# Down weights in quarters, later turnings and later loads in a layer of attention and experts

**Profiler page.** How to read it: one execution, slowest core, us unless ns; L and a number is a source line. 1 busy time by engine, 2 the same in 40 slices (tenths; PEclk the granted TensorE clock), 3 DMA queues, 4 the chain that set the end, 5 groups by cost and what they waited for, 6 DMA issues and landing times.

```text
span 2903.0 us, 44222 instructions; the slowest of 8 cores (2833.4 to 2903.0 us)
## 1 busy us (share of the span) xinstructions
PE 2487.8 (86%) x16033; PEld 1350.0 (47%) x16033; DVE 971.2 (33%) x1792; ACT 672.0 (23%) x1105; POOL 449.1 (15%) x606
## 2 busy tenths in 40 slices
PE   3999889999988894997897887968969789779987
PEld 1444345555544442444563654636536465334433
DVE  3655688888766320120111101111111011101035
ACT  1330077777666210101010110101101111000000
POOL 3000100000000040002321332213223132111011
PEclk8999999999999897998898997989979899889998
DMA  9422391110011199759296592884948839999546
GB/s 200 131 67 40 81 268 46 38 38 16 23 38 70 41 216 236 128 204 181 58 186 135 109 187 68 164 156 81 195 102 152 153 82 192 192 170 189 134 155 250
DMA packets 118165, 375.29 MB, mean 129 GB/s; under 512 B 39876, under 2 KB 42180, under 8 KB 103108
## 3 DMA queue, kind: packets, MB, share of 16 engines
q0 software_dynamic: 88464, 219.32, 44.3%
q1 hardware_dynamic: 19704, 81.83, 8.2%
q10 hardware_dynamic: 9792, 71.31, 6.4%
HBM read 679.56 MB, written 94.37 MB: 267 GB/s over the span
## 4 chain that ended last, share of the span: by engine, by line
PE 65%; DMA 15%; another core or an unknown queue 7%; issue 5%; DVE 4%; ACT 2%; DVEq 1%; POOL 1%; SPq 0%; ACTq 0%; POOLq 0%
PE psum L1041 24%; PE psum L1068 16%; DMA arena<-routed_dn 10%; PE psum L389 4%; PE psum L598 4%; PE psum L553 3%; PE psum L533 3%; PE psum L568 2%; PE psum L358 2%; PE psum L370 2%; DVE arena L672 1%; DMA arena<-accs 1%; DMA arena<-x_tm 1%; DMA out_tm<-arena 1%
## 5 line engine op out<-in xcount | busy, mean ns | idle before, releaser
L1041 PE MATMUL psum<-arena 128*128 128x384 bf16 (+2 forms) x6336 | 1039.1, 325 | 57.7 <-issue 57.6
L1041 PEld LDWEIGHTS psum<-arena 128*128 128x128 bf16 x6336 | 625.3, 99 | 451.5 <-issue 78.4
L1068 PE MATMUL psum<-arena 128*128 128x512 bf16 x2288 | 540.0, 395 | 178.3 <-DMA arena<-routed_dn 152.6
L1068 PEld LDWEIGHTS psum<-arena 128*128 128x128 bf16 x2288 | 229.2, 100 | 483.5 <-issue 238.8
L1187 DVE TENSOR_TENSOR arena<-arena,psum 128x384 bf16<-128x384 bf16 (+2 forms) x198 | 106.8, 539 | 1029.9 <-PE psum L1041 919.5
L992 ACT ACTIVATE arena<-psum 128x384 bf16<-128x384 f32 (+2 forms) x198 | 94.9, 479 | 1384.3 <-PE psum L1041 1263.5
L672 DVE TENSOR_REDUCE arena<-psum 128x1 f32<-128x512 f32 (+1 forms) x608 | 371.0, 643 | 89.2 <-PE psum L536 45.9
L775 ACT ACTIVATE arena<-psum 128x512 bf16<-128x512 f32 x512 | 299.5, 597 | 118.9 <-PE psum L568 88.0
L1206 DVE COPY arena<-psum 128x512 f32<-128x512 f32 x144 | 99.6, 691 | 436.3 <-PE psum L1068 436.3
L533 PE MATMUL psum<-arena 128*128 128x512 bf16 (+1 forms) x608 | 220.1, 372 | 16.1 <-DVE arena L672 15.8
L553 PE MATMUL psum<-arena 128*128 128x512 bf16 x576 | 220.8, 383 | 8.1 <-ACT arena L775 7.3
(11 more groups left out here) (147 smaller groups left out, 1548.1 us busy)
## 6 DMA issues: line engine op xcount, KB each, us to landing
arena<-routed_gu POOLq DMA_DIRECT2D x176, 512.0 KB, 26.6
arena<-routed_dn POOLq DMA_DIRECT2D x88, 512.0 KB, 52.3
ys<-arena ACTq DMA_DIRECT2D x36, 1024.0 KB
arena<-x_tm SPq DMA_DIRECT2D x24, 1024.0 KB, 6.1
arena<-shared_gu POOLq DMA_DIRECT2D x44, 512.0 KB, 32.3
xs<-arena SPq DMA_DIRECT2D x1, 18432.0 KB, 106.6
arena<-xs SPq DMA_DIRECT2D x36, 512.0 KB, 15.5
arena<-shared_dn POOLq DMA_DIRECT2D x22, 512.0 KB, 75.3
```

Of the source, the lines that this page charges most:

```text
L1041: m = pe.matmul(PS(2 * (n % 2) + k, 0, w), ring[j % RING][:, f * 128:(f + 1) * 128], rhs, start=(f == 0), stop=(f == 15))
L1068: m = pe.matmul(PS(4 + n % 3), hid[:, c, b * 128:(b + 1) * 128], ring[j % RING][:, q * 512:(q + 1) * 512], start=(c == 0), stop=(c == NCH ...
```

**Timings so far.**

- time, median of 3 (lowest to highest): 2918.77 us (2904.97 to 2991.91)
- profiled execution: time: 2904.59 us
- profiled execution: span of the slowest core (7), of the fastest (1): 2903.0 us, 2833.4 us
- TensorE matmul busy: 2487.8 us (86%)
- VectorE, ScalarE, GpSimd busy: 971.2, 672.0, 449.1 us
- DMA moved: 375.29 MB, mean 129 GB/s
- gate and up matmuls (L1041): 1039.1 us busy
- down matmuls (L1068): 540.0 us busy, 178.3 us idle before them
- chain that ended last: PE 65%, DMA 15%, DMA of `routed_dn` alone 10%

**Task.**

```python
x = x + attention(layernorm(x))          # q, k, v with biases, rotary positions, causal
h = layernorm(x)
scores = softmax(h @ W_g)
top, idx = top_k(scores, 2)              # combine holds top at idx, 0 elsewhere
gate = silu(einsum('td,edh->teh', h, Wg))
up = einsum('td,edh->teh', h, Wu)
out = einsum('teh,ehd->ted', gate * up, Wd)
routed = einsum('ted,te->td', out, combine)
shared = silu(h @ Ws_gate) * (h @ Ws_up) @ Ws_down
x = x + routed + shared
```

**Change tried.**

- Down weights are laid out by quarters of the output's columns: 12 strips instead of 11, each with four (the third of a quarter with three) 128x512 blocks. Routed passes go through the quarters in the outer loop and the token blocks in the inner one. A down strip's slot is given back when its quarter is done in routed passes.
- Results of routed passes are stored by quarters of 128x512 f32 through eight buffers instead of two of 128x2048.
- During the first shared pass, the six half transposes for the next tile come one by one after the last 6 of the 22 pieces; before, they came one after each chunk (of two pieces) from the sixth on.
- In the last shared pass, the sums are held in seven buffers (`yst` and five in free slots of the ring). Two are loaded from chunk 4 on, five after the gate and up products, the eighth block's after the second block's store; two combines are made ahead of the first adds, and each further one is two blocks ahead.
- In stage one, query weights wait for the value product of tiles 2 and 5 (`s_v` 3 and 6); the table of own positions, the masks and the rows of ones are loaded behind token tile 9, and SyncE's queue waits for the clearing of `kT` only there; the second bias row goes by ScalarE's queue; ScalarE makes the first token copy one step sooner.

```diff
@@ -18,6 +18,10 @@
 HID = 1408
 NCH = 11
 FT = 16
+
+
+NDN = 12
+NST = 2 * NCH + NDN
 EPS = 1e-5
 NEG = -30000.0
 
...
@@ -217,16 +221,9 @@
         sp.dma_start(out=x_in[1], in_=dx[128:256, :]).then_inc(s_x[1], 16)
         for t in range(3):
             sp.dma_start(out=tab[t], in_=dtab[t]).then_inc(s_tab[t], 16)
-        sp.dma_start(out=tab_own, in_=dtabo).then_inc(s_tabo, 16)
-        sp.dma_start(out=maskS, in_=dmaskS).then_inc(s_mask, 16)
-        sp.dma_start(out=maskT, in_=dmaskT).then_inc(s_mask, 16)
-        sp.wait_ge(s_bs, 1)
-        sp.dma_start(out=brow[1:2, 0:1024], in_=blo).then_inc(s_brow[0], 16)
         sp.wait_ge(s_bs, 2)
         sp.dma_start(out=brow[1:2, 1024:3072], in_=blo_q).then_inc(s_brow[1], 16)
         sp.dma_start(out=x_in[2], in_=dx[256:384, :]).then_inc(s_x[2], 16)
-        sp.wait_ge(s_kz, 1)
-        sp.dma_start(out=kT[64:66, :, :], in_=dones.rearrange("a (h t) -> a h t", t=T)).then_inc(s_one2, 16)
         for t in range(3, 17):
             if t < 16:
                 sp.wait_ge(s_xn, t - 2)
@@ -234,12 +231,21 @@
             if t >= 4:
                 sp.wait_ge(s_kf, t - 3)
                 sp.dma_start(out=tab[(t - 1) % 3], in_=dtab[t - 1]).then_inc(s_tab[(t - 1) % 3], 16)
+            if t == 9:
+
+                sp.dma_start(out=tab_own, in_=dtabo).then_inc(s_tabo, 16)
+                sp.dma_start(out=maskS, in_=dmaskS).then_inc(s_mask, 16)
+                sp.dma_start(out=maskT, in_=dmaskT).then_inc(s_mask, 16)
+                sp.wait_ge(s_kz, 1)
+                sp.dma_start(out=kT[64:66, :, :], in_=dones.rearrange("a (h t) -> a h t", t=T)).then_inc(s_one2, 16)
     def one_pool():
         for i in range(4):
             pool.dma_start(out=Wk[:, i * 2048:(i + 1) * 2048], in_=dWk[i]).then_inc(s_wk[i], 16)
         for i in range(4):
             pool.dma_start(out=Wv[:, i * 2048:(i + 1) * 2048], in_=dWv[i]).then_inc(s_wv, 16)
         for c in range(2):
+
+            pool.wait_ge(s_v, 3 + 3 * c)
             if c == 1:
                 pool.wait_ge(s_brow[1], 16)
             for i in range(4):
@@ -255,14 +261,19 @@
 
     def one_act():
         load_act_set(6)
+        act.wait_ge(s_bs, 1)
+        act.dma_start(out=brow[1:2, 0:1024], in_=blo).then_inc(s_brow[0], 16)
         act.wait_ge(s_const, 16)
         for j in range(18):
+            if j == 1:
+                act.wait_ge(s_xt, 1)
+                act.copy(out=xT(0), in_=psum[:, 0:1024].bitcast(BF16)).then_inc(s_xe, 1)
             if j < 16:
                 act.wait_ge(s_mv, j + 1)
                 act.activation(out=lnv[j % 4], in_=mv[j % 4][:, 1:2], func=AF.Ln, bias=EPS)
                 act.drain()
                 act.activation(out=rstd[j % 4], in_=lnv[j % 4], func=AF.Exp, scale=-0.5).then_inc(s_rstd, 1)
-            if 1 <= j < 17:
+            if 2 <= j < 17:
                 t = j - 1
                 act.wait_ge(s_xt, t + 1)
                 if t % 2 == 1 and t >= 5:
@@ -837,6 +848,11 @@
     gy = [M.view(o, 0, 128, E, F32) for o in (O_X, O_X + 8192, O_X + 16384, 194816)]
 
     xrow = [M.view(O_X + 4096 * r if r < 6 else 194816 + 4096 * (r - 6), 0, 128, E, BF16) for r in range(8)]
+
+    yq = [M.view(178432 + 2048 * r, 0, 128, 512, F32) for r in range(8)]
+
+    FREE = (NST * (NU - 1) + 2 * NCH + NDN) % RING
+    fin = [yst[0], yst[1]] + [M.view(R_W + 4096 * ((FREE + 2 * r) % RING), 0, 128, E, F32) for r in range(5)] + [yst[1]]
     rt = [M.view(209152 + 256 * r, 0, 128, 64, F32) for r in range(11)]
 
     def is_shared(u):
@@ -857,11 +873,15 @@
     def first_place(u):
         return TILE[u] * S0 if TILE[u] < NEXP else OV0 + (TILE[u] - NEXP) * SD
 
-    def halves_beside(u, c):
-
-        if u + 1 < NU and 5 <= c < 5 + HALF[u + 2] - HALF[u + 1]:
-            return [c - 5]
-        return []
+    def halves_beside(u, c, i):
+
+
+        nx = HALF[u + 2] - HALF[u + 1] if u + 1 < NU else 0
+        if is_shared(u):
+            k = 2 * c + i - (2 * NCH - nx)
+        else:
+            k = c - 5
+        return [k] if 0 <= k < nx else []
 
     def strip_here(i):
 
...
@@ -891,28 +914,43 @@
 
     def strip_freed(i):
 
-        u, k = i // 33, i % 33
+        u, k = i // NST, i % NST
         if k < 22:
             return (s_u if k % 2 else s_g), ITEM[u] + (k // 2 + 1) * len(pieces(u))
-        return s_dn, 4 * BLK[u + 1]
+        if is_shared(u):
+            return s_dn, 4 * BLK[u + 1]
+        return s_dn, 4 * BLK[u] + ((k - 22) // 3 + 1) * (places(u) // 128)
+
+
+    Q0, QN = 4 * BLK[1], 4 * BLK[NU - 1] - 4 * BLK[1]
+
+    def quarters_stored(engine):
+        for r in range(8):
+            engine.wait_ge(s_sq[r], 16 * ((QN + 7 - r) // 8))
 
     gu_bound = pool.to_reg(NEXP * 22 * 128 - 1)
-    dn_bound = pool.to_reg(NEXP * NCH * 128 - 1)
+    dn_bound = pool.to_reg(NEXP * NDN * 128 - 1)
+
+    def filled(k):
+
+        return 1536 if k >= 22 and k % 3 == 0 else E
 
     def strips_pool(lo, hi):
         for i in range(lo, hi):
-            u, k, r = i // 33, i % 33, i % RING
+            u, k, r = i // NST, i % NST, i % RING
             if i >= RING:
                 pool.wait_ge(*strip_freed(i - RING))
             if is_shared(u):
                 v = 0 if u == 0 else 1
                 rows = dSGU[v, k // 2, k % 2] if k < 22 else dSDN[v, k - 22]
-                pool.dma_start(out=ring[r], in_=rows).then_inc(s_f[r], 16)
+                w = filled(k)
+                pool.dma_start(out=ring[r][:, 0:w], in_=rows[:, 0:w]).then_inc(s_f[r], 16)
             elif TILE[u] < NEXP:
                 e = TILE[u]
                 rows = (dRGU[(e * 22 + k) * 128:(e * 22 + k + 1) * 128, :] if k < 22 else
-                        dRDN[(e * NCH + k - 22) * 128:(e * NCH + k - 21) * 128, :])
-                pool.dma_start(out=ring[r], in_=rows).then_inc(s_f[r], 16)
+                        dRDN[(e * NDN + k - 22) * 128:(e * NDN + k - 21) * 128, :])
+                w = filled(k)
+                pool.dma_start(out=ring[r][:, 0:w], in_=rows[:, 0:w]).then_inc(s_f[r], 16)
             else:
                 j = TILE[u] - NEXP
                 table, idx, k0, bound = (dRGU, idx_gu, k, gu_bound) if k < 22 else (dRDN, idx_dn, k - 22, dn_bound)
...
@@ -932,12 +970,10 @@
                 pool.indirect_dma_start(
                     out=dxs, out_offset=bass.IndirectOffsetOnAxis(ap=sl[:, p:p + 1], axis=0),
                     in_=xrow[p], in_offset=None).then_inc(s_sc, 16)
-        strips_pool(RING, 33 * NU)
-
-        last = BLK[NU - 1]
+        strips_pool(RING, NST * NU)
+
         pool.wait_ge(s_u, ITEM[NU - 1])
-        pool.wait_ge(s_sto[0], 16 * ((last + 1) // 2))
-        pool.wait_ge(s_sto[1], 16 * (last // 2))
+        quarters_stored(pool)
         for n in range(16):
             sl = (slot1, slot2)[n % 2]
             if n >= 4:
...
@@ -984,32 +1019,50 @@
         load_act_set(18)
         for u in range(NU):
             for c in range(NCH):
+                if u == NU - 1 and c == 4:
+
+                    quarters_stored(act)
+                    for b in range(2):
+                        load_sums(b)
                 for i, (c0, w) in enumerate(pieces(u)):
                     n = ITEM[u] + c * len(pieces(u)) + i
                     act.wait_ge(s_g, n + 1)
                     if n >= 2:
                         act.wait_ge(s_h, n - 1)
                     act.activation(out=sg[n % 2][:, 0:w], in_=PS(2 * (n % 2), 0, w), func=AF.Silu).then_inc(s_si, 1)
-                for k in halves_beside(u, c):
-                    b, hf = k // 2, k % 2
-                    act.wait_ge(s_gt, HALF[u + 1] + k + 1)
-                    act.copy(out=xgT[(u + 1) % 2][:, 8 * hf:8 * hf + 8, b * 128:(b + 1) * 128],
-                             in_=PB(7).rearrange("p (f t) -> p f t", t=128)).then_inc(s_gc, 1)
+                    for k in halves_beside(u, c, i):
+                        b, hf = k // 2, k % 2
+                        act.wait_ge(s_gt, HALF[u + 1] + k + 1)
+                        act.copy(out=xgT[(u + 1) % 2][:, 8 * hf:8 * hf + 8, b * 128:(b + 1) * 128],
+                                 in_=PB(7).rearrange("p (f t) -> p f t", t=128)).then_inc(s_gc, 1)
             nb = places(u) // 128
             if u == NU - 1:
-                for k in range(2):
-                    n = BLK[u] + k
-                    act.wait_ge(s_sto[n % 2], 16 * (n // 2))
-                    load(dacc, k, n)
-            for b in range(nb):
-                n = BLK[u] + b
-                store(dys if not is_shared(u) else dacc if u == 0 else dout,
-                      b * 128 if is_shared(u) else first_place(u) + b * 128, n)
-                if is_shared(u) and b + 2 < nb:
-                    act.wait_ge(s_sto[n % 2], 16 * (n // 2 + 1))
-                    load(dx2 if u == 0 else dacc, b + 2, n + 2)
-        for r in range(2):
-            act.wait_ge(s_sto[r], 16 * ((BLK[NU] + 1 - r) // 2))
+
+                act.wait_ge(s_u, ITEM[NU])
+                for b in range(2, 7):
+                    load_sums(b)
```

(123 more changed lines are left out.)

**Estimate beforehand.** TensorE was taken to set the pace wherever its weights are there, the change acting where it waits. Terms 100 + 15 + 33 + 22 + 18 = 188 us led from 2918.77 us to about 2731 us, range 2670 to 2800 us.

**Outcome.** Change in run time: -6.2%.

The kernel after takes 2732.22 us (median of 4, lowest 2728.48), the kernel before 2955.34 us over 4 executions, of which the two that count for the ratio took 2904.97 and 2918.77 us. The ratio is 0.9379, 95% interval 0.9316 to 0.9442: 6.2% faster. Now and then all cores of one die (cores 0 to 3 or 4 to 7) run slower at a lower granted clock, whatever the kernel, and such executions are left out of ratios and comparisons.

What follows compares the result with a forecast made beforehand.

Steps and rivals of the forecast that it cites:

- Down weights: Down product of the 384-place routed tiles: starting with three strips removes two thirds of the 152.6 us wait, 100 us.
- the higher clock: Routed down products: TensorE pauses less and keeps its higher clock, some 15 us more.
- Room for the transfers: Second stretch of the large tile's down product: transfers fill only 0.56 of the DMA engines, so there is room.
- the early return of slots: Routed down product: strips come free 3 at a time, not at the tile's end; no size of its own.
- Late turnings: First shared pass: turning after 17 of 22 pieces, not 12, cuts the 40.1 us scattered-row wait by 33 us.
- Stage one: Front: third tile's load no longer waits behind a 13.76 us clearing, query weights out of the way; 18 us.
- The end: Last shared pass: five more sum buffers and two combines made earlier take off 22 us; output stores and gathers remain.
- a kernel bound by memory: Rival: shared memory bounds the weights, only front and end gain, about 2870 us; chance 0.04 given for within 2%.

**Why the prediction was right in the sum and wrong in a term.**

The forecast was 2731 us, down 188 us from 2918.77 us; measured are 2732.22 us. That the two agree so closely is luck: one term was about twice too large, and a cost that had no term made up for it.

The main cause of the outcome lies in the 14 routed tiles, which took 1335.9 us on the slowest core before (core 7) and take 1206.1 us on the slowest core after (core 0), 130 us less. It is double. With the indirect loads taken out of the kernel before, these tiles take 1264.5 us on core 7. So some 71 us are what bursts of indirect loads cost: eleven ring slots came back at once, GpSimd issued 14 or more indirect loads in a row, and TensorE stalled beside them on cores 4 to 7 (57.6 us idle on core 7, inside groups of matmuls that wait for nothing); now slots come back three at a time. The other 58 us are the down product's, which starts with the three strips of one quarter while the rest arrive. Both parts are also shown by undoing them. With the slots returned late the kernel took about 2841 us, and with the indirect loads gone as well about 2737 us; with the down product held until all twelve strips were in, it took about 2870 us. The split into 71 and 58 us rests on one execution of the kernel before without indirect loads (2844.97 us, against 2918.22 us or more with them).

- **Down weights, forecast 100 us of their wait and 15 us for the higher clock.** The wait itself fell nearly as forecast, by 95.0 us on core 0 (185.0 to 90.0) and 73.1 us on core 7 (152.6 to 79.5). The time did not follow: 58 us for 115. On core 0, 20 us of the wait belonged to the bursts, as it is 165.3 us in the kernel before without indirect loads, and 9.7 us of wait for gate and up weights are new. For the clock nothing can be booked. It rose from 0.91 to 0.96 over the routed part of core 0, but the matmuls did not get shorter: the 2112 of 128x256 take 273 ns on the mean before and after, the 2816 of 128x384 take 326 ns.
- **Room for the transfers, and the early return of slots.** The forecast read from a DMA share of 0.56 in the large tile's down product that there was room, and counted on strips coming free three at a time. In the part where TensorE waited the share was 0.99, and 0.18 only behind it; in the kernel after it is 0.98 through the product, and there this gain probably ends; no run tests it. The early return did not shorten the wait for down weights: with the slots returned late it was 89.1 us on core 0, for 90.0 us. What the early return did was to break up the bursts.
- **The burst of indirect loads, forecast nothing.** The profile before had the line, idle time of the gate and up matmuls "by issue" of 57.6 us in 67 pieces on core 7, and it was read as no part of the sum. The matmuls of 128x256 were also slower there, by 31 us (267.0 us busy, for 236.4 us on core 0), and part of both was given back by shorter waits for down weights (152.6 us, for 165.6 us without indirect loads). Of 115 us forecast for the routed tiles 58 us came, and these 71 us filled the gap.
- **Late turnings, forecast 33 us.** The transposes of the next tile's rows, made later in the first shared pass, were to wait 33 us less. Their wait fell from 40.1 to 4.5 us on the slowest cores (37.8 to 4.5 us on core 0). 25 us of it arrived at the start of the first routed tile. 6.9 us were given back right behind: TensorE reaches the first shared down product earlier, and waits there for adds whose rows (`x2s`) are not loaded yet.
- **Stage one, forecast 18 us.** A clearing by GpSimd was to leave the path, and query weights to come later. The query product starts 10.3 us sooner on core 0 (199.9 for 210.2 us) and attention ends 8.4 us sooner. The clearing of 13.76 us left the chain, but the next wait took its place: 16.4 us for the value weights. With stage one and the turnings put back alone the kernel took 2769.9 and 2772.17 us, so the two are worth some 40 us, where the forecast had 51; the sections of the traces show 33 us of it at the start of the first routed tile.
- **The end, forecast 22 us, from more buffers for the sums.** Last pass and end take 252.1 us, before 266.5: 14 us. No run put this part back alone. TensorE still waits 13.4 us for adds there, and before the combines VectorE waits 11.6 us for gathered rows, in the last profile rows of the kernel after:

```profile
L1125 PE MATMUL psum<-arena 128*128 128x512 bf16 x352 | 81.6, 396 | 13.4 <-DVE arena L1260 13.4
L1231 DVE SCALAR_TENSOR_TENSOR arena<-arena 128x2048 f32<-128x2048 f32 x16 | 37.6, 2350 | 12.3 <-DMA arena<-ys,arena 11.6 <-issue 0.7
```

The sums' loads left the path, as said; the gathers of routed results, which wait for free buffers, took their place. The DMA engines are busy 0.80 of this stretch, before 0.70.

The strongest other way, a kernel bound by memory at about 2870 us, did not come: the transfers moved as much (375.31 MB, before 375.29 MB) in less time, 138 GB/s for 129. The smaller stores of 256 KB cost nothing that the traces show.

**What to carry to other kernels.**

Look at every core before summing waits: the slowest core of the kernel before was slow for a reason that half the cores did not have, and a forecast from its waits alone left that reason out. Idle time "by issue" inside a group of matmuls that has no waits belongs in the sum; look then at what GpSimd issues in the same microseconds. Before you read room for transfers from a DMA share, split the stretch where the wait ends: 0.56 here was 0.99 during the wait and 0.18 after it. Starting a product with the first quarter of its weights shortened the wait for them. Handing ring slots back in small lots did not shorten it further; it kept GpSimd's queue from issuing in one burst.

**What was not expected of the hardware.**

A row of indirect loads from GpSimd slowed TensorE on cores 4 to 7 and not on cores 0 to 3. On core 0 of the kernel before, GpSimd issued 22 in a row from 1591.72 us, one each 1.30 us, and TensorE made its 192 matmuls of 128x256 in 21.12 us beside them. On core 7, with 14 in a row, one each 1.26 us, TensorE began to falter 7.4 us after the first (in five of the six small tiles) and slowed to one matmul in about 1.46 us. It ran evenly again 3.2 us after the last of them had ended, in all six. In the kernel after with slots returned late the stretch reads so on core 5:

```profile
core 5: us, PE busy (x) PEld busy (x) DVE busy (x) ACT busy (x) POOL busy (x), PEclk, DMA share, GB/s
1549.00:1557.50 8.50, 8.04 (x71) 6.72 (x69) 1.11 (x2) 0.39 (x1) 5.94 (x6) 1.00 0.18 53
1557.50:1572.50 15.00, 4.97 (x18) 1.57 (x19) 0.04 (x1) 0.38 (x1) 8.92 (x9) 0.59 0.04 0
```

The DMA engines are nearly idle in it (share 0.04), so it is no want of data or of DMA bandwidth, and the granted clock falls to 0.59, which alone would not explain 18 matmuls where 71 went through in 8.5 us. Fifteen direct loads in a row in 7.94 us, in the kernel before without indirect loads, did not do it. The number of indirect loads in a row is not the whole rule. On core 7 TensorE faltered after six of them, but on core 5 of the kernel after, eight in a row (1532.41 to 1542.22 us) did nothing. With stage one and the turnings put back alone, cores 6 and 7 stalled for 7.1 and 7.8 us in one small tile, though there GpSimd never issued more than five in a row.

What passes between the two engines stays open: the runs show that the indirect loads cause it and that the late return brings it, not by which path, and not why one die alone has it to any size.

TensorE's want of instructions is the first guess. The Trainium skill says under "Runtime: NRT & Kernel Launch", section "Instruction fetch mechanics", that engines fetch instructions in 16 KiB blocks by a DMA queue of their own, ahead of use, and that this is mostly hidden. On core 7 one such packet (0.02 MB) landed between 1606 and 1610 us, in the midst of the stall, and the stall went on for 6 us or more. In the first of the six stalls, from 1416 to 1430 us, the profile shows no packet of instructions on core 7 from 1408 to 1434 us, and TensorE recovered all the same. That speaks against a late block as the cause, but no run tests the fetch.
